# Gating the last layer's residual on ScalarE and GpSimd in place of VectorE

**Profile.** One profiled execution on the slowest core, in us unless ns is written; L12 is line 12 of the kernel. 1 busy time (PEld: TensorE's weight loads), 2 busy tenths in 40 slices (PEclk: granted clock), 3 DMA queues, 4 the chain that ended last, 5 costly groups with the idle time before them and its releaser, 6 DMA issues.

```text
span 3641.6 us, 164882 instructions
## 1 busy us (share of the span) xinstructions
PE 3363.5 (92%) x73444; PEld 2076.7 (57%) x73444; DVE 2977.7 (82%) x3125; ACT 2455.1 (67%) x3333; POOL 2909.5 (80%) x2478
## 2 busy tenths in 40 slices
PE   7999999689999999999999999999999999998986
PEld 4666666355555555555555655555555555555553
DVE  7888888578888888888887888888888878898884
ACT  6777777456667666676666777666766667666663
POOL 3655555678889888898888989888888888988883
PEclk9999999799999999999999999999999999999998
DMA  1000000245454545454455455454545454554442
GB/s 64 5 5 5 8 5 28 54 101 125 113 117 115 119 104 131 112 126 110 114 121 121 114 116 120 110 126 98 128 101 131 106 118 106 133 118 115 104 114 60
DMA packets 163889, 347.77 MB, mean 96 GB/s; under 512 B 32877, under 2 KB 42353, under 8 KB 156913
## 3 DMA queue, kind: packets, MB, share of 16 engines
q1 hardware_dynamic: 163184, 337.23, 39.5%
HBM read 24.62 MB, written 4.19 MB: 8 GB/s over the span
## 4 chain that ended last, share of the span: by engine, by line
PE 52%; DVE 10%; issue 6%; SPq 5%; POOL 3%; DMA 3%; ACT 2%; DVEq 0%; ACTq 0%; POOLq 0%
PE psA L693 29%; PE psB L693 20%; SPq L485 4%; DVE h L1323 3%; DMA kf<-h 2%; PE psB L749 2%; DVE ts L1315 2%; DVE sum L1334 2%; POOL sq L1430 1%; ACT vo L1039 1%; DVE h L1305 1%; PE psA L749 1%; DVE otl L1296 1%; ACT pb L1046 1%; DMA qf<-h 1%
## 5 line engine op out<-in xcount | busy, mean ns | idle before, releaser
L1397 POOL TENSOR_TENSOR pt<-wk,pt 128x256 f16<-128x256 f32 (+3 forms) x256 | 368.1, 1455 | 284.6 <-ACT pt L930 195.0
L1430 POOL TENSOR_TENSOR sq<-sq 128x512 f32<-128x512 f32 x384 | 489.8, 1282 | 98.1 <-ACT sq L1013 95.9
L1425 POOL TENSOR_TENSOR h<-h,ts 128x512 f32<-128x512 f32 x384 | 498.6, 1298 | 11.8 <-DVE ts L1315 11.4
L1426 POOL TENSOR_TENSOR h<-h,ts 128x512 f32<-128x512 f32 x384 | 497.8, 1296 | 0.0
L1450 POOL TENSOR_TENSOR pb<-pb,rc 128x1024 f32<-128x1024 f32 x192 | 367.7, 1915 | 114.2 <-DVE rc L1336 114.0
L1323 DVE TENSOR_TENSOR h<-h,psA 128x1024 f32<-128x1024 f32 x288 | 331.2, 1205 | 7.5 <-PE psA L693 6.9
L1305 DVE TENSOR_TENSOR h<-psA,t_rot 128x1024 f32<-128x1024 f32 x240 | 290.0, 1208 | 28.5 <-ACT sq L1013 15.1
L1013 ACT ACTIVATE sq<-psA 128x1024 f32<-128x1024 f32 x240 | 245.9, 1025 | 74.8 <-PE psA L693 73.8
L1315 DVE TENSOR_TENSOR ts<-psA,t_rot 128x1024 f32<-128x1024 f32 x240 | 291.0, 1213 | 0.0
L1327 DVE TENSOR_REDUCE negm<-psA 128x16 bf16<-128x1024 f32 x96 | 117.0, 1219 | 158.7 <-PE psA L693 158.7
L1334 DVE TENSOR_REDUCE sum<-pb 128x16 f32<-128x1024 f32 x192 | 232.6, 1211 | 2.1 <-ACT pb L1046 0.5
(11 more groups left out here) (372 smaller groups left out, 10829.4 us busy)
## 6 DMA issues: line engine op xcount, KB each, us to landing
qf<-h SPq DMA_DIRECT2D x768, 136.0 KB
kf<-h SPq DMA_DIRECT2D x768, 136.0 KB, 2.4
vev<-vo SPq DMA_DIRECT2D x192, 256.0 KB, 4.0
vev<-vo SPq DMA_DIRECT2D x192, 224.0 KB, 4.5
stage<-wqk SPq DMA_DIRECT2D x24, 256.0 KB, 4.6
stage<-wvl SPq DMA_DIRECT2D x12, 256.0 KB, 4.2
stage<-wof SPq DMA_DIRECT2D x12, 256.0 KB
xb<-xt SPq DMA_DIRECT2D x8, 256.0 KB, 7.7
```

The lines of the kernel that those rows point to most:

```text
L1397: e.tensor_tensor(pt[g][pr][:, :, 1, o:o + w], wk[(slot_of(s)[0] - 1) % SLOTS][:, :, 0:w], pt[g][pr][:, :, 0, o:o + w], ALU.subtract).then ...
L1425: e.tensor_tensor(halves_of(h, 0), halves_of(h, 0), t[1], ALU.subtract)
L1426: e.tensor_tensor(halves_of(h, 1), halves_of(h, 1), t[0], ALU.add).then_inc(ended["ad"])
L1430: e.tensor_tensor(sqb[c][:, 0, :], sqb[c][:, 0, :], sqb[c][:, 1, :], ALU.add).then_inc(ended["qa"])
```

**Old kernel.**

| | before |
|---|---|
| time, median of 3 runs (range) | 3649.29 us (3648.15 to 3652.07) |
| profiled execution: its time, its span | 3643.34 us, 3641.6 us |
| PE busy | 3363.5 us (92%) |
| DVE busy | 2977.7 us (82%) |
| POOL busy | 2909.5 us (80%) |
| ACT busy | 2455.1 us (67%) |
| mean granted TensorE clock | 0.979 of full speed |

**Computes.**

```python
x = x + ga * _L0_attn_ref(h, ...)
h = _layernorm(x, axis=-1) * (1 + cb) + sb
x = x + gb * _L0_ffn_ref(h, ...)
...
# inside _L0_ffn_ref
for i in range(DEPTH):          # DEPTH = 6
    x = attn_layer(shift_tokens(x), ...) + x
    x = ffn_layer(shift_tokens(x), ...) + x
return x
```

**Change tried.** In the last layer ScalarE forms `gb * xr` for all 128 partitions into a new tile `f_x`, in two instructions behind `lw`. GpSimd adds `f_x` to `kept` in one instruction behind `fl`. VectorE's `fr` keeps one instruction of 128 partitions, which adds the gated feed-forward result out of PSUM. The lists of steps are as before.

```diff
+        f_x = sb("f_x", [128, S])
...
# SyncE
             for b in range(NB):
-                e.wait_ge(s_z, b + 1)
                 e.wait_ge(*done("fr", NB * (L - 1) + b))
                 e.dma_start(out[b], kept[b]).then_inc(s_out, 16)
...
# ScalarE, step lw
                     e.activation(f_c[:, :], psum(("la", v))[:, 0:512], ACT.Copy).then_inc(ended["lw"])
+                    b = v % NB
+                    if v >= NB * (L - 1):
+                        if b:
+                            e.wait_ge(s_y, b)
+                        e.activation(f_x[0:64, :], xb[0:64, b, 0:S], ACT.Copy, scale=t_mod[0:64, 5, b:b + 1])
+                        e.activation(f_x[64:128, :], xb[64:128, b, 1:S + 1], ACT.Copy, scale=t_mod[64:128, 5, b:b + 1]).then_inc(s_z)
...
# VectorE, step fr
                         y = kept[b]
-                        e.wait_ge(s_x1d[b], 32)
-                        e.scalar_tensor_tensor(out=y[0:64, :], in0=xb[0:64, b, 0:S], scalar=t_mod[0:64, 5, b:b + 1],
-                                               in1=y[0:64, :], op0=ALU.mult, op1=ALU.add).then_inc(s_y)
-                        e.scalar_tensor_tensor(out=y[64:128, :], in0=xb[64:128, b, 1:S + 1], scalar=t_mod[64:128, 5, b:b + 1],
-                                               in1=y[64:128, :], op0=ALU.mult, op1=ALU.add).then_inc(s_y)
-                        e.wait_ge(s_y, 2 * b + 2)
+                        e.wait_ge(s_y, b + 1)
                         e.wait_ge(*done("fo", v))
-                        e.scalar_tensor_tensor(out=y[0:64, :], in0=o[0:64, 0:512], scalar=t_gz[0:64, b:b + 1], in1=y[0:64, :],
-                                               op0=ALU.mult, op1=ALU.add).then_inc(s_z)
-                        e.scalar_tensor_tensor(out=y[64:128, :], in0=o[64:128, 0:512], scalar=t_gz[64:128, b:b + 1],
-                                               in1=y[64:128, :], op0=ALU.mult, op1=ALU.add).then_inc(ended["fr"])
+                        e.scalar_tensor_tensor(out=y, in0=o[:, 0:512], scalar=t_gz[:, b:b + 1], in1=y, op0=ALU.mult, op1=ALU.add
+                                               ).then_inc(ended["fr"])
...
# GpSimd, step fl
                     e.tensor_tensor(f_cl[:, :], f_c[:, :], f_ch[:, :], ALU.subtract).then_inc(ended["fl"])
+                    b = v % NB
+                    if v >= NB * (L - 1):
+                        e.wait_ge(s_x1d[b], 32)
+                        e.wait_ge(s_z, b + 1)
+                        e.tensor_tensor(kept[b], kept[b], f_x[:, :], ALU.add).then_inc(s_y)
```

More of the change, by code:

```diff
@@ L310, in program @@
         ot2 = [sb(f"ot{z}", [128, 2, 2, 2, S], F16) for z in "hl"]
-        f_a, f_c, f_r = (sb("f_" + x, [128, S]) for x in ("a", "c", "r"))
+        f_a, f_c, f_r, f_x = (sb("f_" + x, [128, S]) for x in ("a", "c", "r", "x"))
         f_g = [sb(f"f_g{j}", [128, S]) for j in range(3)]
```

**Estimate beforehand.** It took VectorE's in-order list in the last layer, where `fr` holds up TensorE, as the bound. 15 us gained on VectorE less 7 us lost to ScalarE's copies gave about 8 us: 3641 us, range 3634 to 3649 us.

**Outcome.** About level: a run takes 0.4% less time than it did.

| | before | after |
|---|---|---|
| time, median of 22 runs each (range) | 3649.3 us (3639.26 to 3659.89) | 3634.32 us (3620.62 to 3647.53) |
| ratio, with its 95% interval | | 0.996 (0.9948 to 0.9971) |
| span of the profiled execution | 3641.6 us | 3623.1 us |

The change makes the kernel 0.4% faster, 15.0 us by the medians. Measured once more beside other runs, it took 3629.48 us against 3647.11 us, ratio 0.9952 (0.9935 to 0.9969).

What follows compares the result with a forecast made beforehand.

Steps and rivals of the forecast that it cites:

- The gain on VectorE: Last layer, `fr`: VectorE reaches its next step about 4 us sooner; some 2.5 us gained in six samples, 15 us.
- TensorE's 2.38 us on the bank: Last layer: a matmul waits 2.38 us for the PSUM bank that `fr` frees; 9.5 us in four samples.
- So I count some 2.5 us gained per sample, not 4: Step after `fr`: its TensorE input needs a GpSimd result behind the new 1.3 us add, so 2.5 us gained.
- The ScalarE term, 7 us: Two copies of 0.59 us ahead of `ptb`'s instruction: about 1 us of TensorE's wait, seven times, 7 us back.
- later slack: Slack after the wait on `ptb` hides some of the 7 us loss; gain then a little over 8 us.
- The end: At the kernel's very end one 0.76 us instruction goes; copies cost about 0.4 us ahead of the last layer norm.
- The rival: Copies' and add's delays run on, over 2 us per sample; earlier VectorE awaits keys' DMA: about 3654 us; no separate chance.

**Why the prediction was right, and where it was off.**

The forecast was 3641 us, about 8 us faster: 15 us gained on VectorE less 7 us lost on ScalarE. Measured were 15.0 us, by the interval of the ratio 10.6 to 19.0 us. The way it went and both mechanisms were right. The gain on VectorE was sized too small, and the net loss on ScalarE perhaps too large. The range, down to 3634 us, held the measured 3634.32 us by 0.3 us only; that it did is luck.

**The main cause: VectorE's `fr`, the step that forms the output, stood just ahead of a step for whose result TensorE waits.** `fr` has two instructions that gate the residual and two that add the gated feed-forward result out of a PSUM bank. In five samples of the last layer the four held VectorE for 4.9 us ahead of the product `h`; with the change this gap is 1.46 us in four of them and 1.1 us in the fifth. TensorE waited 14.0 us in six samples for the bank that `fr` reads and 4.4 us in five for that `h`, and both waits are gone. That it is the place, and not the amount of work, was shown by a kernel with all four instructions still on VectorE, but the two that gate the residual moved ahead of an instruction for which VectorE idled 3.5 us: it took 3620.03 us against 3639.34 us, ratio 0.9955 (0.9939 to 0.9972), with VectorE busy 306.93 us where before it was 308.09 us in the same stretch.

**The wait of TensorE on the PSUM bank was the symptom.** The prediction opened with TensorE's 2.38 us on the bank, but its sum went by how much sooner VectorE comes to its next step, and that was the right quantity. A kernel with the same four instructions, the bank freed first and the gating behind, had none of that wait. It waited 17.9 us on `h` instead of 14.0 us on the bank and 4.4 us on `h`, and took 3653.75 us, ratio 1.0042 (1.0023 to 1.006).

**The step that was mis-sized: "So I count some 2.5 us gained per sample, not 4".** The prediction set 1.5 us aside because the new GpSimd add would delay the product's input. In the trace `h` moved up by 3.4 us against the VectorE instruction ahead of `fr` (4.9 to 1.46 us), for the add delayed it by only 0.33 us: without add and copies VectorE waited 0.48 us ahead of `h`, with the add 0.81 us. Most of the add hid because TensorE goes in its own order too and came to the matmul that makes the product's input only 0.26 us before GpSimd had its operand ready. In the profiles 18.4 us of TensorE's waits went and 1.1 us came for GpSimd, 17.3 us in place of the 15. The times say the same less sharply: the two gating instructions moved within VectorE gained 19.3 us, the change without its two copies 22.1 us, and without copies and add 17.9 us, but the interval of each still holds 15 us.

GpSimd was relieved besides. Beside VectorE's pair two of its instructions took 1.72 and 2.35 us, and without it 1.28 and 1.91 us, so 0.9 us of the add's 1.27 us came back, behind the product's input. The Trainium skill bears on this in "GPSIMD Engine Reference", section "8. Key points": GpSimd and VectorE share their SBUF interfaces and contend when a VectorE instruction has two SBUF inputs. The trace agrees: with both inputs in SBUF the pair took 1.68 and 1.65 us beside GpSimd, and 0.73 and 0.75 us near the end of the kernel before, where GpSimd was idle:

```profile
3628.45 0.73 DVE L1372 SCALAR_TENSOR_TENSOR stage<-xb,t_mod,stage 64x512 f32<-64x512 f32 x1
3629.22 0.75 DVE L1374 SCALAR_TENSOR_TENSOR stage<-xb,t_mod,stage 64x512 f32<-64x512 f32 x1
```

**The ScalarE term, 7 us: the wait came as forecast, its net price is not settled.** The copies took 0.71 and 0.72 us and not 0.59, and TensorE waited up to 1.3 us on `ptb`, the tile that ScalarE makes right behind them, in each of six samples, 7.8 us in all. By the medians the price is anything from 0 to 7 us: without the copies 22.1 us were gained, without copies and add 17.9 us, and with both 15.0 us and, measured once more, 17.6 us, on different chips and with intervals that overlap. That a longer delay at this place does cost was shown by making the copies twice: 3645.26 us against 3629.48 us on one chip, 15.8 us more, with 10.4 us more of this wait and TensorE's clock 0.96 against 0.99 in the stretch. The "later slack" that was to hide some of the loss did show in part. TensorE's waits on the keys' DMA were 3.0 and 2.5 us in the two profiles with the copies and 0 with the copies twice, but 7.0 us before and 4.1 to 6.6 us in three kernels with an earlier VectorE and no copies. With one profile of most kernels that is a hint and not shown.

**What the sum leaves open.** 17.3 us less 7.8 us is 9.5 us of the 14.2 us between the two profiles. The other 4.7 us lie in TensorE's other waits, 4.0 us of less waiting for the keys' DMA among them, and no run tells how much of that is the change's.

**The end.** The prediction counted 0.76 us off and 0.4 us on. From the last sample's `lw` to the end it was 33.0 us before and 31.8 us after; the last two instructions of 0.74 and 0.76 us became one of 0.75 us. The other half a microsecond was not traced to an instruction.

**The rival.** The prediction's way to the other side, that the copies and the add run on for over 2 us per sample, to 3654 us, came about in part only when the copies were doubled: 2.8 us on `ptb` and a gain of 1.9 us left, with an interval that includes none.

**What to carry to other kernels.**

A wait on a freed buffer can name the first reader that a late engine holds up, and not the cause. Before an order is changed to free the buffer sooner, ask what else in that engine's list comes late: four instructions in another order only moved the wait and cost 0.4%, while two of them placed where their own engine idled gave 0.45%. When work goes to another engine, look at which instruction it lands ahead of: a second pair of copies, 1.44 us of ScalarE per sample, cost 15.8 us.

**What the runs showed of the hardware.**

The granted clock made the price of a wait depend on how it is divided. Before, a wait of 2.04 to 2.38 us on the bank and one of 0.74 or 0.91 us on `h` stood apart in five samples. Only in the fourth did the clock fall behind them:

```profile
3464.13 0.39 PE L693 MATMUL psA<-f_ch,w1l 128*128 128x512 f16 x1 [2.37 <-DVE t_tab L1380]
...
3466.51 0.44 PE L693 MATMUL psB<-ptb,vev 64*64 64x32 f32 x8 [0.74 <-DVE h L1323]
```

```profile
3464.00:3475.00 11.00, 10.13 (x152) 6.85 (x153) 7.64 (x9) 2.74 (x3) 5.28 (x6) 0.56 0.54 123
```

In the other four it kept its upper level (2.4 GHz), as in the sample of the timeline that the change's was compared with:

```profile
3404.00:3409.00 5.00, 4.89 (x148) 3.81 (x149) 4.76 (x6) 1.89 (x2) 2.62 (x3) 1.00 0.47 108
```

It fell once more in that stretch, behind a wait of 2.01 us for the keys' DMA:

```profile
3546.00:3551.00 5.00, 4.98 (x79) 2.26 (x80) 1.23 (x1) 2.46 (x5) 4.21 (x6) 0.66 0.52 126
```

With the two waits joined to one of 3.31 to 3.65 us (the bank freed first), the clock fell behind it in all five samples, to 0.55 to 0.70 in the 5 or 10 us that followed. Over the stretch it was 0.95 in place of 0.98, and TensorE took 348.53 us in place of 337.24 us for the same matmuls. That is 11.3 of the 13.6 us by which the stretch grew. The Trainium skill has this in "TensorE: Matmul & The Clock Gate", section "HAM oscillation — how this bites in real kernels": a wait for data inside a loop can send the clock back to its lower level, and the loop pays for it again in each turn. The trace agrees for the joined wait; what made the clock fall in one sample of the kernel before and not in the others stays open.

Equal kernels also scatter: the change ran from 3620.62 to 3647.53 us. With one profile of most kernels, only what lies behind a common landmark could be compared.
